# Graph attention on eight cores: wider first transfers, later last node loads, a final group of two blocks

### What is the reference?

```python
H = X @ W_fc + b_fc                          # X: 8192 x 256, W_fc: 256 x 256
s_src = H @ w_att[:256]
s_dst = H @ w_att[256:]
scores = s_src[:, None] + s_dst[None, :] + b_att
scores = where(A > 0, scores, -1e9)          # A: 8192 x 8192 int32 of 0 and 1
alpha = softmax(scores, axis=1)
out = layernorm(X + alpha @ H)               # over the last axis, eps 1e-5
```

### What was edited?

The two loads of the small weight array (1,044 and 1,028 bytes a partition) become one, the two loads of the first edge chunk (4 KB a partition) become one of 8 KB, and the first nodes are issued by SyncE after the weights, ahead of the first edges, and no longer by ScalarE. Node loads get a slot of their own: the nodes of blocks 14 and 15 are loaded ahead of chunks 25 and 26 (before: 21 and 22), those of 6, 8 and 9 ahead of chunks 5, 10 and 11 (before: 8, 12 and 13), those of 11 and 12 ahead of 17 and 19 (before: 16 and 17). The row constants follow chunk 6 (before: 15). Segments, score slots and spread slots are set anew; the final group is two blocks, and one projection and one row's end of the first half move behind the last products. GpSimd raises the rescale factor and the first block's weights in one instruction. Row tile 6 is normalised on VectorE, not ScalarE. Every engine reads the flag before it branches as before, but SyncE does so ahead of its wait for the stores.

```diff
-SEG_BLOCKS = (1, 1, 2, 2, 2, 2, 3, 3)
+SEG_BLOCKS = (1, 1, 2, 3, 3, 2, 2, 2)
-LAST_BLOCKS = 3
+LAST_BLOCKS = 2
-SOURCE_SLOT, BIAS_SLOT, SUM_SLOT, FOLD_SLOT, GUARD_SLOT = 6, 19, 9, 25, 27
-ROW_LOADS_AFTER = 15
+SOURCE_SLOT, BIAS_SLOT, FOLD_SLOT, TOTAL_SLOT, GUARD_SLOT = 6, 12, 26, 28, 29
+ADD_AT = (None,) + tuple(min(q + 8, 20) for q in range(1, 11)) + (20, 22, 23, 26, 26)
+ROW_LOADS_AFTER = 6
+SCORE_AT = (None, 0, 2, 2, 4, 4, 5, 9, 10, 11, 16, 17, 19, 20, 24, 25)
+LOAD_AT = SCORE_AT[:NB - 2] + (25, 26)
-SPREAD_AT = (None, 1, 3, 6, 10, 14, 18, 23)
+SPREAD_AT = (None, 1, 3, 6, 12, 18, 21, 26)
...
-            return IT <= r < RT - 1
+            return IT <= r < RT - 2
...
-            for k, (c0, c1) in enumerate(((0, WT_COLS[1]), (WT_COLS[1], WT_COLS[2]))):
-                sp.dma_start(att_WT[:, c0:c1], WT[:, c0:c1]).then_inc(wt_in[k], 16)
+            sp.dma_start(att_WT[:, :], WT).then_inc(wt_in, 16)
+            load_nodes(0)
             for n, (b, h) in enumerate(CHUNKS):
                 if n:
-                    for q in SCORED_IN[n]:
+                    for q in LOADED_AT[n]:
                         load_nodes(q)
...
-                    for part in range(2):
-                        at = slice(part * CW // 2, (part + 1) * CW // 2)
-                        sp.dma_start(raw[:, 0, at], adjT[b, h, :, at]).then_inc(raw0_in[part], 16)
+                    sp.dma_start(raw[:, 0, :], adjT[b, h]).then_inc(raw0_in, 16)
...
             sp.wait_ge(flag_set, 1)
+            again = sp.value_load(flag[0:1, 0:1], min_val=0, max_val=1)
             sp.wait_ge(stored, 16 * 4)
-            with general_path(sp, ahead, "general_sp"):
+            with general_path(sp, ahead, "general_sp", again):
...
-                nc.gpsimd.tensor_tensor(rescale[:, s:s + 1], euler[:, 0:1], top_drop[:, s:s + 1], ALU.pow)\
-                  .then_inc(rescale_set, 1)
                 pool.wait_ge(above_set, s)
                 for b in range(SEG_START[s], SEG_START[s + 1]):
-                    of_block = slice(b * JT, (b + 1) * JT)
-                    nc.gpsimd.tensor_tensor(e[:, of_block], euler[:, :], above[:, of_block], ALU.pow).then_inc(e_set, 1)
+                    with_factor = b == SEG_START[s]
+                    cols = slice(e_cols(b).start - with_factor, e_cols(b).stop)
+                    nc.gpsimd.tensor_tensor(e[:, cols], euler[:, 0:JT + with_factor], above[:, cols], ALU.pow).then_inc(e_set, 1)
...
-            act.dma_start(x_all[:, 0:JT, :], x_nodes[0].rearrange("p (t d) -> p t d", t=JT)).then_inc(x_in[0], 16)
...
-                if n in OPENED and b and b in SEG_START:
-                    rescale_high(segment_of(b))
+                if n + 1 in SECOND_OPENED:
+                    rescale_high(SECOND_OPENED[n + 1])
...
-            for r in range(IT):
+            for r in range(IT - 1):
                 end_of(dve, fast, r)
...
                 if r == IT:
+                    end_of(dve, fast, IT - 1)
+                    normalise_dve(dve, fast, IT - 2)
+                elif r == IT + 1:
                     normalise_dve(dve, fast, IT - 1)
-                if r >= IT + 2:
+                else:
                     end_of(dve, fast, r - 2)
...
             def between_tiles(i):
+                if i == 0:
+                    project(pe, fast, IT - 1)
```

More of the change, by code:

```diff
@@ L50 @@
 OPENED = {AT[(b, 0)]: b for b in range(NB)}
+SECOND_OPENED = {AT[(SEG_START[s], 1)]: s for s in range(1, SEGS)}
 PARTS = 2
 WARM_UP, WARM_ON, WARM_LAST = 23, 24, 24
-SOURCE_SLOT, BIAS_SLOT, SUM_SLOT, FOLD_SLOT, GUARD_SLOT = 6, 19, 9, 25, 27
-ROW_LOADS_AFTER = 15
+SOURCE_SLOT, BIAS_SLOT, FOLD_SLOT, TOTAL_SLOT, GUARD_SLOT = 6, 12, 26, 28, 29
+ADD_AT = (None,) + tuple(min(q + 8, 20) for q in range(1, 11)) + (20, 22, 23, 26, 26)
+ROW_LOADS_AFTER = 6
 CONSTANTS = 12
@@ L69, in segment_of @@
     return max(s for s in range(SEGS) if SEG_START[s] <= b)
[L72 to L82, removed]
-SPREAD_AT = (None, 1, 3, 6, 10, 14, 18, 23)
-SPREAD_BANK = (0, 0, 1, 4, 5, 6, 7, 2)
+SCORE_AT = (None, 0, 2, 2, 4, 4, 5, 9, 10, 11, 16, 17, 19, 20, 24, 25)
+LOAD_AT = SCORE_AT[:NB - 2] + (25, 26)
+SPREAD_AT = (None, 1, 3, 6, 12, 18, 21, 26)
+SPREAD_BANK = (0, 0, 1, 4, 5, 6, 3, 7)
 SPREADS = {n: s for s, n in enumerate(SPREAD_AT) if s}
-TOTAL_PIECES = ((6, 0, SIDE - E1), (7, SIDE - E1, 2 * (SIDE - E1)), (5, 2 * (SIDE - E1), D))
-SCORED_IN = {n: [q for q in range(1, NB) if score_slot(q) == n] for n in range(NCH)}
-TOP_STARTS = {top_slot(s): s for s in range(1, SEGS)}
+TOTAL_PIECES = ((4, 0, SIDE - E1), (5, SIDE - E1, 2 * (SIDE - E1)), (6, 2 * (SIDE - E1), D))
+SCORED_IN = {n: [q for q in range(1, NB) if SCORE_AT[q] == n] for n in range(NCH)}
+LOADED_AT = {n: [q for q in range(1, NB) if LOAD_AT[q] == n] for n in range(NCH)}
+TOP_STARTS = {SCORE_AT[SEG_START[s + 1] - 1]: s for s in range(1, SEGS)}
 def build(nc, x_nodes, adjT, WT, W_b, out):
@@ L125, in build @@
         s_src = sb("s_src", [P, RT])
-        e = sb("e", [P, NT])
+        e = sb("e", [P, NT + SEGS - 1])
         top_part = sb("top_part", [P, SEGS])
@@ L129, in build @@
         shift = sb("shift", [P, 1])
[L130 to L133, removed]
+        above = sb("above", [P, NT + SEGS - 1])
+        euler = sb("euler", [P, JT + 1])
         guard = sb("guard", [P, G_ROWS])
@@ L152, in build @@
         bx, batt = row_consts[:, KD * D:KD * D + D], row_consts[:, KD * D + D:KD * D + D + 1]
-        wt_in = [sem("wt_in0"), sem("wt_in1")]
+        wt_in = sem("wt_in")
         consts_in = sem("consts_in")
-        raw0_in = [sem("raw0_in0"), sem("raw0_in1")]
+        raw0_in = sem("raw0_in")
         x_in = [sem(f"x_in{b}") for b in range(NB)]
@@ L163, in build @@
         shift_set, above_set, drop_set = sem("shift_set"), sem("above_set"), sem("drop_set")
-        e_set, rescale_set = sem("e_set"), sem("rescale_set")
+        e_set = sem("e_set")
         den_hi_set, den_set, hi_set, g_set = sem("den_hi_set"), sem("den_set"), sem("hi_set"), sem("g_set")
@@ L203, in side, with e_cols, rescale @@
             return banks[:, r, SIDE:SIDE + P]
+        def e_cols(b):
+            first = b * JT + segment_of(b)
+            return slice(first, first + JT)
+        def rescale(s):
+            first = e_cols(SEG_START[s]).start - 1
+            return slice(first, first + 1)
         def g_slot(b):
@@ L302, in general_path @@
         @contextmanager
-        def general_path(engine, ahead, name):
-            again = engine.value_load(flag[0:1, 0:1], min_val=0, max_val=1)
+        def general_path(engine, ahead, name, again):
             engine.br_cond(again == 0, name, block.end_bb).branch_hint(ahead)
@@ L329, in _ @@
                 if n == 0:
-                    for part in range(2):
-                        at = slice(part * CW // 2, (part + 1) * CW // 2)
-                        sp.dma_start(raw[:, 0, at], adjT[b, h, :, at]).then_inc(raw0_in[part], 16)
-                    for q in SCORED_IN[0]:
+                    sp.dma_start(raw[:, 0, :], adjT[b, h]).then_inc(raw0_in, 16)
+                    for q in LOADED_AT[0]:
                         load_nodes(q)
@@ L386, in _ @@
             pool.wait_ge(flag_set, 1)
-            with general_path(pool, ahead, "general_pool"):
+            again = pool.value_load(flag[0:1, 0:1], min_val=0, max_val=1)
+            with general_path(pool, ahead, "general_pool", again):
                 for h in range(HALVES):
@@ L410, in high @@
                 for t in range(JT):
-                    j = b * JT + t
-                    nc.scalar.activation(g_slot(b)[:, t, 0, 0:D], x_all[:, j, :], ACT.Copy, scale=e[:, j:j + 1])\
+                    at = e_cols(b).start + t
+                    nc.scalar.activation(g_slot(b)[:, t, 0, 0:D], x_all[:, b * JT + t, :], ACT.Copy, scale=e[:, at:at + 1])\
                       .then_inc(hi_set, 1)
             def rescale_high(s):
-                act.wait_ge(rescale_set, s)
+                act.wait_ge(e_set, SEG_START[s] + 1)
                 act.wait_ge(mm_done, block_done(SEG_START[s] - 1))
+                if s == SEGS - 1:
+                    act.wait_ge(prior_set, len(TOTAL_PIECES))
                 for r in range(IT, RT):
-                    nc.scalar.activation(bank(r)[:, 0:E1], bank(r)[:, 0:E1], ACT.Copy, scale=rescale[:, s:s + 1])\
+                    nc.scalar.activation(bank(r)[:, 0:E1], bank(r)[:, 0:E1], ACT.Copy, scale=e[:, rescale(s)])\
                       .then_inc(rescaled[1], 1)
@@ L448, in _ @@
                 transposed(act, fast, r)
-            for r in range(IT, RT - 1):
-                normalise_act(act, fast, r)
+            for r in range(IT, RT):
+                if on_act(r):
+                    normalise_act(act, fast, r)
             act.wait_ge(flag_set, 1)
-            with general_path(act, ahead, "general_act"):
+            again = act.value_load(flag[0:1, 0:1], min_val=0, max_val=1)
+            with general_path(act, ahead, "general_act", again):
                 for n in range(HALVES * NB):
```

(58 more changed lines are left out.)

### Where does the old version spend its time?

The page is one execution under the profiler, slowest core; times in us unless marked ns, Lnnn a source line. Parts: engine busy times, 40 slices in busy tenths (PEclk is TensorE's granted clock), DMA queues, the critical chain, the costliest instruction groups (busy, mean ns, idle before and its releaser), DMA issues.

```text
span 162.2 us, 3266 instructions; the slowest of 8 cores (160.9 to 162.2 us)
## 1 busy us (share of the span) xinstructions
PE 140.5 (87%) x1175; PEld 118.3 (73%) x1175; DVE 115.0 (71%) x404; ACT 109.7 (68%) x169; POOL 33.5 (21%) x58
## 2 busy tenths in 40 slices
PE   6397877959799989997998699999999999999920
PEld 5286765848588868885886588878888888887710
DVE  0247888292829596999799969999979664375760
ACT  3006749379967995999197949968899996700430
POOL 2000030140060008000700074000960000142260
PEclk9999997899999999999999999999999999999996
DMA  3899999999999999999999999999999940000323
GB/s 88 183 335 328 351 311 344 331 362 327 318 381 321 326 352 347 333 309 332 325 323 327 312 350 339 366 325 331 335 356 335 346 196 4 4 0 0 131 77 61
DMA packets 8082, 43.88 MB, mean 271 GB/s; under 512 B 896, under 2 KB 1408, under 8 KB 4096
## 3 DMA queue, kind: packets, MB, share of 16 engines
q1 hardware_dynamic: 7920, 43.13, 80.2%
q10 hardware_dynamic: 144, 0.52, 1.1%
HBM read 42.60 MB, written 1.05 MB: 269 GB/s over the span
## 4 chain that ended last, share of the span: by engine, by line
DMA 34%; PE 32%; ACT 12%; DVE 7%; issue 6%; POOL 3%; SPq 3%; ACTq 0%
DMA raw<-in_adjT 34%; PE banks L751 27%; ACT mask L429 8%; PE banks L241 3%; ACT G L412 2%; DVE G L520 2%; ACT banks L420 2%; DVE junk_dve L481 2%; SPq L316 1%; POOL rstd L271 1%; PE banks L226 1%; PE banks L737 1%; DVE y L251 1%; POOL e L380 1%; DVE stats L256 1%
## 5 line engine op out<-in xcount | busy, mean ns | idle before, releaser
L751 PE MATMUL banks<-G,mask 128*128 128x257 f16 x1024 | 119.2, 275 | 5.7 <-ACT mask L429 4.5
L751 PEld LDWEIGHTS banks<-G,mask 128*128 128x128 f16 x1024 | 99.6, 98 | 22.7 <-issue 6.1
L429 ACT ACTIVATE mask<-raw,step_bias 128x1024 f16<-128x1024 int32 x62 | 67.2, 1143 | 3.9 <-DMA raw<-in_adjT 3.7
L412 ACT ACTIVATE G<-x_all,e 128x256 f16<-128x256 f32 x64 | 27.2, 501 | 15.4 <-issue 8.8
L520 DVE SCALAR_TENSOR_TENSOR G<-x_all,e,G 128x256 f16<-128x256 f32 x64 | 26.7, 480 | 7.2 <-ACT G L412 7.2
L375 POOL TENSOR_TENSOR rescale<-euler,top_drop 128x1 f32<-128x1 f32 x7 | 6.5, 924 | 93.2 <-DVE top_drop L504 93.2
L481 DVE CUSTOM_DVE_ANT_0 junk_dve<-x_all,wd 128x256 bf16<-128x256 f32 x60 | 21.7, 422 | 0.0
L380 POOL TENSOR_TENSOR e<-euler,above 128x4 f32<-128x4 f32 x15 | 18.7, 1263 | 0.0
L528 DVE TENSOR_SCALAR banks<-banks,rescale 128x257 f32<-128x257 f32 x28 | 11.7, 485 | 8.8 <-PE banks L751 7.7
L547 DVE TENSOR_TENSOR xsum<-xsum,x_all 128x1024 f32<-128x1024 f32 x14 | 17.1, 1220 | 0.0
L420 ACT ACTIVATE banks<-banks,rescale 128x257 f32<-128x257 f32 x28 | 10.7, 438 | 1.6 <-PE banks L751 1.6
(11 more groups left out here) (65 smaller groups left out, 73.6 us busy)
## 6 DMA issues: line engine op xcount, KB each, us to landing
raw<-in_adjT SPq DMA_DIRECT2D x31, 1024.0 KB, 16.1
x_all<-in_x_nodes SPq DMA_DIRECT2D x15, 512.0 KB, 17.2
raw<-in_adjT SPq DMA_DIRECT2D x2, 512.0 KB, 9.0
x_all<-in_x_nodes ACTq DMA_DIRECT2D x1, 512.0 KB, 5.3
out<-y SPq DMA_DIRECT2D x1, 512.0 KB, 2.8
row_consts<-in_W_b SPq DMA_DIRECT2D x1, 384.5 KB, 14.8
out<-y SPq DMA_DIRECT2D x1, 256.0 KB, 3.9
out<-y SPq DMA_DIRECT2D x2, 128.0 KB, 2.8
```

What stands on the lines that cost most here:

```text
L412: nc.scalar.activation(g_slot(b)[:, t, 0, 0:D], x_all[:, j, :], ACT.Copy, scale=e[:, j:j + 1])\
L429: nc.scalar.activation(mask[:, n % MSK, at], raw[:, n % RAW, at], ACT.Sigmoid, bias=step_bias[:, 0:1], scale=200.0).then_inc(mask_set, 1)
L751: return nc.tensor.matmul(bank(h * IT + i)[:, 0:E1], mask[:, n % MSK, at:at + P], g_slot(b)[:, t, part, 0:E1], start=(b == 0 and t == 0 an ...
```

### What were the times without the change?

| what | value |
|---|---|
| time, median of 3 runs | 164.76 us (164.64 to 166.04) |
| profiled execution, its own time | 163.97 us |
| its span, slowest core | 162.2 us (cores 160.9 to 162.2) |
| TensorE matmuls, busy | 140.5 us, 87% |
| VectorE, ScalarE, GpSimd busy | 115.0, 109.7, 33.5 us |
| DMA | 43.88 MB, 271 GB/s on average over the span |
| chain that ended last | DMA 34%, TensorE 32%, ScalarE 12%, VectorE 7% |

### What was expected?

Edge stream to bound the kernel up to about 107 us, then TensorE. Gains of 1.5 (late nodes), 0.7 (start) and 0.5 us (tail), less 0.3 to 0.5, summed to about 2.3 us less: 162.4 us, range 160.2 to 164.6.

### What happened to the run time?

New time over old: 0.9897, so faster.

The changed kernel took 163.18 us (median of 4 runs, 162.72 to 163.53); the kernel before took 164.70 us beside it (164.29 to 166.04). The ratio is 0.9897, 95% interval 0.9865 to 0.9930: 1.0% faster. In the profiled execution the slowest core's span is 161.3 us; the cores have 159.4 to 161.3 us.

What follows compares the result with a forecast made beforehand.

Steps and rivals of the forecast that it cites:

- the late nodes: Edge stream, chunks 22 to 24: last 1 MB of nodes moved behind them, 3 us earlier at 333 GB/s, counted as 1.5 us.
- the tail: Behind the last products: one row's end and one projection moved there were to cost 0.3 to 0.5 us.
- the start: First loads, 5 to 9 us at 151 GB/s: wider rows mending a third bring the whole edge stream about 0.7 us sooner.
- What bounds the kernel: Whole kernel: the edge stream bounds it up to about 107 us, then TensorE, nearly full, sets the end.
- The way to slower: Ahead of chunk 26: scoring block 15 waits for its late load, TensorE stands, about 166.5 us; slower by over 1% 0.09.
- The later chunks 10 to 12: Earlier loads for blocks 6, 8 and 9 make these chunks up to 4 us later; idle time behind should absorb it.
- The flag: Kernel's tail: flag read under the store and one GpSimd shift of 0.27 us gone, together 0.5 us less.
- The sum: Whole kernel: all terms together make about 2.3 us less, for 162.4 us.

### Why was the prediction right: the late nodes keep a lead that had no term, and the tail takes more?

**The main cause.** The time fell by 1.0% (164.70 to 163.18 us) because the products come to chunk 18 1.8 us sooner (a chunk is 1 MB of edges and 32 matmuls), and because the last 1 MB of nodes no longer goes ahead of the edges of chunks 22 to 24, so that TensorE can keep this lead. With only that load put back to where it was, and all else as changed, the kernel took 166.84 us where the kernel before took 166.43 (ratio 0.9992, 0.9950 to 1.0034): without it nothing is left of the gain.

**Where the lead comes from is no term of the prediction.** From chunk 6 to chunk 18 the products take 49.9 us in the kernel before and 47.2 in the changed one. The five profiles of kernels with the new segments, slots and loads of the other blocks have 47.2 to 48.5 us, the three without them 49.2 to 51.3; the start and the early flag read make no such difference. The edges of chunk 18 also land 1.9 us sooner. Segments and loads were not run apart, so which of them makes the lead stays open.

**What bounds the kernel.** The prediction let the edge stream bound the first 107 us and TensorE the rest. On the chain of waits that held, and the change moved the border: in the trace before, the last edge load on the chain landed at 106.6 us, after at 98.5 us. But TensorE had little to win ahead of that border: in the kernel before it is idle for only 1.0 us from chunk 18 (92.4 us) to chunk 28 (130.6 us).

**The size of the late nodes: right, in part by luck.** 1 MB at 333 GB/s was to bring the edges of chunks 22 to 24 3 us sooner, of which 1.5 us were counted as a gain over the kernel before, since chunks 19 and 20 were little less critical. The edges of chunk 22 landed 3.7 us sooner. But the kernel before stood only 0.6 us (median) for the mask of chunk 22, so the late nodes alone could have won little there; that they were not run alone leaves this an estimate from its trace. They are worth more in the changed kernel, which comes to these chunks sooner: the ratio lost with the load put back, 0.9992 less 0.9897, is 0.95% or 1.6 us across two chips, and beside a kernel on the same chip with the late loads (and another order of VectorE's work at the end, worth 0.07 us in its trace) it was 2.4 us. TensorE's idle time from chunk 18 to chunk 28 was 3.6 us with the load put back and 1.2 us as changed.

**The way to slower: the stand came, but not from the load.** Scoring block 15 after its late load was to hold TensorE at the spread (two matmuls that give the new top score to all partitions) ahead of chunk 26. TensorE did stand there, for 0.74 us on the slowest core, and of the 2.4 us that the products were ahead at chunk 25, 1.1 were left at chunk 26. But the nodes were there: on the slowest core they landed at 117.2 us and the last scores started at 120.3, behind VectorE's low part, which had waited for ScalarE. With the nodes loaded early again, so that they landed at 105.2 us (median), TensorE stood 1.0 us (median) at the same spread. The stand ate into the gain and did not turn it.

**The start: wrong mechanism.** Wider rows were to raise the 151 GB/s of 5 to 9 us and so bring the whole edge stream 0.7 us sooner. The rate rose there to 268 GB/s, but the next 4 us fell from 395 to 320, and the first 16 us moved 3.77 MB against 3.73. What came sooner is the first product, by 1.6 us, because VectorE had the weights at 4.59 us and not at 6.37 (slowest cores). It then ran into the same edges: chunk 2 is 0.3 us ahead, and chunk 3 1.0 us behind, because chunk 2 ran at a lower granted clock. Alone in the kernel before, the new start took 164.22 us against 164.72, 0.28% less (0.9945 to 0.9998), and its profile shows no lead from chunk 22 on. The changed kernel with the start of before took 165.39 us against 164.46 of a changed kernel with another order on VectorE, and its products came 0.3 us (chunk 20) to 0.7 us (chunk 28) later. So how much of the start lasts stays open. The Trainium skill (Perfetto Trace Analysis, section DMA Optimizations) says that batching small transfers into larger ones can raise throughput much; the bytes moved in the first 16 us do not show it here, where these loads are under 2 MB.

**The later chunks 10 to 12 were absorbed**, as predicted: chunk 12's edges landed 2.7 us later and its products started 3.4 us later, and at chunk 18 the products were 1.8 us sooner than before.

**The flag.** The early read and one GpSimd shift were put at 0.5 us together. The read alone, in the kernel before, took 165.68 us against 166.43 (0.44%, 0.73 us): the load of the flag (477 ns) and its register work (186 ns) had stood behind the last store. The Trainium skill (DMA: Bandwidth & Descriptors, section Latency and other measured facts) puts a floor of about 600 ns on such a load; the trace has 477 ns for the instruction, which is less, and the trace decides. The shift was not tried alone.

**The tail was the mis-sized term.** One row's end and one projection behind the last products were to cost 0.3 to 0.5 us. From chunk 28's first product to the flag it took 27.00 us before and 28.01 after: 1.0 us. It is the same wherever chunk 28 starts: 27.0 us on every core of three profiles with the old tail, 27.9 to 28.0 on every core of five with the new one. By the trace VectorE is the limit: from the end of the first half's last projection to the flag it is busy 9.1 of 10.6 us, where it was busy 8.9 of 12.7 before. When the next sums were taken ahead of that row's end, the last product came 1.16 us sooner after chunk 28 and the flag only 0.07 us. The shorter last group and row tile 6 on VectorE also belong to this tail; the pieces were not run apart.

**The sum.** Predicted were 2.3 us; measured 1.5. In the traces (medians of the cores) it is 1.4: 1.8 won by chunk 18, 0.1 lost from there to chunk 28, 1.0 lost from chunk 28 to the flag, 0.7 won behind it. So the time came into the range by a sum with other parts: the lead had no term, the start's 0.7 us are not shown, and the tail cost about twice its price. A rough check across two chips fits: flag read alone -0.44%, start alone -0.28%, the tail +0.62% (1.02 of 164.7 us), together -0.10%, against -0.08% (-0.50 to +0.34) of the kernel that lacks only the late nodes. The joined GpSimd instructions were not run alone.

### What carries over to other kernels?

When one queue feeds two kinds of data, put each load as late as its own consumer allows: here a megabyte in front of the edges of chunk 22 made them land 3.6 us later and the kernel take 2.4 us more. It pays where the consumer comes early enough to wait; the kernel before, which came later, stood only 0.6 us for the same edges. A sooner start buys little if the next operand lands when it did. Before moving work behind the last products, see how full the engine that does it is there.

### What did the hardware show that was not expected?

TensorE's granted clock fell where the start was made faster. Below is the window from 24 to 30 us on core 3, first of the kernel before, then of the kernel after (start:end, length, busy us of TensorE, its weight loads, VectorE, ScalarE and GpSimd, clock, DMA share, GB/s):

```profile
24.00:30.00 6.00, 4.80 (x44) 4.25 (x45) 4.45 (x23) 5.51 (x8) 0.26 (x1) 1.00 1.01 343
```

```profile
24.00:30.00 6.00, 6.00 (x41) 4.73 (x40) 1.85 (x11) 3.37 (x6) 0.54 (x1) 0.73 0.97 332
```

The mean of 0.73 is a stretch partly at 1.2 and partly at 2.4 GHz, after TensorE had stood 2.8 us for a mask (1.8 us before), and chunk 2 took 5.4 us where it took 3.7. Over all profiles, chunk 2 was slowed on 3 of 24 cores with the old start (core 4 each time) and on 30 of 40 with the new one (core 4 each time, and others). With it the first products, 0.3 us ahead at chunk 2, were 1.0 us behind at chunk 3. The length of the stand alone does not tell on which core the clock falls: with the old start a stand of 3.1 us kept the clock and one of 2.0 us lost it.

The chips differ: the kernel before took 164.7 us on one and 166.4 on another, and the edges of chunk 20 landed about 1.9 us later there, so a gain in transfer order need not be the same size everywhere.
